# TensorE's order in an attention pair, and keys spread by DMA, in a windowed attention and top-1 expert kernel

### What does this kernel compute?

```python
# x: 8 batches x 512 tokens x 128; 16 heads of 8; a window of 32 keys
x = x + attn(layernorm(x))
#   qkv = x @ W_qkv + b_qkv; scores = q k^T / sqrt(8)
#   masked to 0 <= i - j < 32; softmax; times v; @ W_out + b_out
x = x + ffn(layernorm(x))
#   logits = x @ w_router (8 wide); the best one picks one of 7 experts
#   (or none): out = 2 * prob * (up * silu(gate)) @ down
#   plus a shared expert on every token
```

### Which lines change?

On TensorE, the weighing of the values of the pair before is split into two runs of one tile each, before and after the first subtraction of maxima; the jobs for the next batch (turn of x, or queries; then keys, or values) stand in two places of each pair and are made one batch ahead where it was up to two. ScalarE's evictions follow that order. From batch 2 on, ScalarE evicts the keys once, into `K`, and the sync engine spreads them into `Kx` by 16 DMAs a batch, of 8 rows by 512 elements each, ahead of the value DMAs of that batch; the first scores of the batch wait for them. VectorE's moments of most pairs come one pair later, and GpSimd normalises ahead of a weight split.

```diff
         xs = sb("xs", [P, RING, ROW])
+        K = sb_over("xs", "K", [P, T])
...
+            def spread_keys(n):
+                sp.wait_ge(k_ready, n + 1)
+                sp.wait_ge(s_done, PPB * (n - 1))
+                for g in range(NG):
+                    for h in range(HPG):
+                        r = slice(g * BLK + h * HD, g * BLK + (h + 1) * HD)
+                        sp.dma_start(Kx[r, n % 2, h, BLK:], K[r, :]).then_inc(k_in, 16)
...
             for n in range(B):
+                if n >= 2:
+                    spread_keys(n)
                 for half in range(2):
                     spread_values(n, half)
                     load_or_pad()
                     load_or_pad()
...
                 residual(p)
-                split(p, False)
                 if h == 1 and b + 3 < B:
                     normalise(b + 3)
+                split(p, False)
                 split(p, True)
...
             def evict_k(n, odd):
                 act.wait_ge(k_done, n + 1)
+                if n >= 2:
+                    if n >= 3:
+                        act.wait_ge(k_in, 16 * NH * (n - 2))
+                    nc.scalar.activation(
+                        K[:, :], psB[:, :], ACT.Identity, bias=bqkv_sb[:, 1:2], scale=1.0
+                    ).then_inc(k_ready, 1)
+                    return
                 for h in range(HPG):
...
-            def pair(p, edge=None):
+            def pair(p):
 
                 b, h = divmod(p, PPB)
-                odd = b % 2
+                n, odd = b + 1, (b + 1) % 2
+                if h == 0 and 0 < p and n < B:
+                    evict_xnT(n)
+                if h == 1 and n < B:
+                    evict_q(n, odd, first=n < 2)
                 exponentials(p, 0)
                 exponentials(p, 1)
+                if p == 0:
+                    evict_xnT(n)
+                if h == 0 and n < B:
+                    evict_k(n, odd)
                 if p > 0:
                     evict_proj(p - 1)
...
+                if h == 1 and n < B:
+                    evict_v(n, odd, first=n < 2)
...
                 turn_probs(p, 0)
                 turn_probs(p, 1)
-                if p > 0:
+                if p > 5 * PPB:
+                    moments_after(p - 1)
+                elif p > 1:
+                    moments_after(p - 2)
+                if p == 5 * PPB:
                     moments_after(p - 1)
...
                     pe.wait_ge(k_ready, b + 1)
+                    if b >= 2:
+                        pe.wait_ge(k_in, 16 * NH * (b - 1))
...
-            for p in range(2, NP):
+            for p in range(1, NP):
                 b, h = divmod(p, PPB)
+                n = b + 1
+                weigh_values(p - 1, 0)
+                if n == B:
+                    turn_rows(2 * h)
+                elif h == 0:
+                    turn_x(n)
+                else:
+                    queries(n)
                 shift_scores(p, 0)
-                if h == 0 and b + 1 < B:
-                    values(b + 1)
-                if h == 1 and b + 2 < B:
-                    keys(b + 2)
...
+                weigh_values(p - 1, 1)
                 shift_scores(p, 1)
+                if n == B:
+                    turn_rows(2 * h + 1)
+                elif h == 0:
+                    keys(n)
+                else:
+                    values(n)
                 project(p - 1)
                 if p + 1 < NP:
                     scores(p + 1)
...
-                weigh_values(p)
+            turn_rows(NJ)
+            route_wide()
...
```

More of the change, by code:

```diff
@@ L209, in windowed_attention_top1_moe_kernel @@
         v_in = [sem(f"v_in{h}") for h in range(2)]
+        k_in = sem("k_in")
         s_done, max_done, shifted = sem("s_done"), sem("max_done"), sem("shifted")
@@ L1250, in shift_scores, with weigh_values @@
                 last.then_inc(shifted, 1)
-            def weigh_values(p):
+            def weigh_values(p, t):
                 b, half = divmod(p, PPB)
[L1255 to L1270, removed]
+                if t == 0:
+                    pe.wait_ge(pt_done, (p + 1) * HALVES)
+                    if p > 0:
+                        pe.wait_ge(on_done, p)
+                        pe.wait_ge(proj_ready, p)
+                    pe.wait_ge(v_in[half], 16 * 2 * NJ * b + 16 * 2 * NJ)
+                for hh in range(HPG):
+                    for c in range(2):
+                        for g in range(NG):
+                            at = (((g % GPH) * TPP + t) * HPG + hh) * KEYS + c * BLK
+                            last = mm(
+                                psO[g * BLK : (g + 1) * BLK, t, hh * NJ * VW : (hh + 1) * NJ * VW],
+                                PT[:, g // GPH, at : at + BLK], VD[:, half * TPP + t, c, :, g * HPG + hh, :],
+                                start=(c == 0), stop=(c == 1),
+                            )
+                last.then_inc(pv_done, 1)
             def project(p):
@@ L1403, in _ @@
             scores(1)
-            queries(1)
             keys(1)
[L1406 to L1415, removed]
-            for p in range(2, NP):
-                b, h = divmod(p, PPB)
-                shift_scores(p, 0)
-                if h == 0 and b + 1 < B:
-                    values(b + 1)
-                if h == 1 and b + 2 < B:
-                    keys(b + 2)
-                if p >= NP - 2:
-                    turn_rows(2 * (p - NP + 2) + 1)
-                shift_scores(p, 1)
+            for p in range(1, NP):
+                b, h = divmod(p, PPB)
+                n = b + 1
[6 more added lines that the diff above has]
+                    queries(n)
+                shift_scores(p, 0)
+                weigh_values(p - 1, 1)
+                shift_scores(p, 1)
+                if n == B:
[4 more added lines that the diff above has]
+                    values(n)
                 project(p - 1)
@@ L1428, in _ @@
                     scores(p + 1)
[L1429 to L1439, removed]
-                weigh_values(p)
+            turn_rows(NJ)
+            route_wide()
+            pe.wait_ge(weights_split, 4)
+            pe.wait_ge(shared_in[2], 16)
+            shared_up(0, 0, first=True)
+            for t in range(TPP):
+                weigh_values(NP - 1, t)
             shared_up(0, 1, first=True)
```

### Where does the old version spend its time?

How to read it: one execution, slowest core, us unless ns; L and a number is a source line. 1 busy time by engine, 2 the same in 40 slices (tenths; PEclk the granted TensorE clock), 3 DMA queues, 4 the chain that set the end, 5 groups by cost and what they waited for, 6 DMA issues and landing times. The chain is left out here.

```text
span 359.0 us, 12446 instructions
## 1 busy us (share of the span) xinstructions
PE 313.4 (87%) x5014; PEld 259.5 (72%) x5014; DVE 222.3 (62%) x505; ACT 167.8 (47%) x289; POOL 171.8 (48%) x240
## 2 busy tenths in 40 slices
PE   8968977778787867899599999989999999999980
PEld 8845655556665646589388888868999999999970
DVE  4985777787777878768965333344555555555540
ACT  1656745546364755465332222224555445555430
POOL 6651363645536555749377754462333333333331
PEclk9989999999999999999999999999999999999996
DMA  8974244333334311100012321213222322222200
GB/s 209 353 242 123 57 127 132 105 98 99 101 105 150 104 37 41 24 3 2 0 38 85 112 84 62 83 56 81 69 69 72 78 69 63 68 69 74 74 1 0
DMA packets 40425, 30.66 MB, mean 85 GB/s; under 512 B 5792, under 2 KB 36772, under 8 KB 40370
## 3 DMA queue, kind: packets, MB, share of 16 engines
q1 hardware_dynamic: 36800, 23.17, 23.5%
q0 software_dynamic: 2880, 6.43, 5.1%
q10 hardware_dynamic: 690, 0.26, 0.4%
HBM read 13.72 MB, written 11.95 MB: 72 GB/s over the span
## 5 line engine op out<-in xcount | busy, mean ns | idle before, releaser
L600 POOL DMA_INDIRECT out<-y,tok_u x38 | 37.3, 982 | 72.1 <-DVE y L1159 72.1
L1174 DVE SCALAR_TENSOR_TENSOR Pr<-psS,xs,PT 128x256 f32<-128x256 f32 x76 | 33.3, 480 | 44.7 <-PE psS L1496 44.5
L668 ACT ACTIVATE Pr<-psS 128x1024 f32<-128x1024 f32 x32 | 32.5, 1024 | 28.4 <-PE psS L1246 28.3
L893 DVE STREAM_TRANSPOSE PT<-Pr 128x1024 f32<-128x1024 f32 x32 | 39.3, 1240 | 6.7 <-ACT Pr L668 5.7
L1512 PEld LDWEIGHTS psB<-down_sb,Pr 128*128 128x128 f32 x304 | 39.7, 191 | 4.3 <-issue 1.0
L986 DVE TENSOR_TENSOR hT<-psS,PT 128x512 f32<-128x512 f32 x32 | 22.1, 691 | 32.0 <-PE psO L1394 24.0
L751 ACT ACTIVATE PT<-psS 128x512 f32<-128x512 f32 x32 | 19.1, 598 | 48.2 <-PE psS L1382 37.8
L863 DVE TENSOR_REDUCE row_max<-psS 128x16 fp32r<-128x1024 f32 x32 | 37.7, 1220 | 5.3 <-PE psS L1234 5.2
L1512 PE MATMUL psB<-down_sb,Pr 128*128 x304 | 40.1, 275 | 0.8 <-ACT Pr L787 0.8
L430 POOL TENSOR_TENSOR rows<-rows,proj 128x256 f32<-128x256 f32 x15 | 11.0, 732 | 58.7 <-ACT proj L674 55.5
L1265 PEld LDWEIGHTS psO<-VD,PT 128*32 128x32 f32 x2048 | 21.8, 108 | 13.8 <-issue 13.6
(11 more groups left out here) (197 smaller groups left out, 696.8 us busy)
## 6 DMA issues: line engine op xcount, KB each, us to landing
sorted_rows<-pad_row SPq DMA_DIRECT2D x19, 264.0 KB, 3.6
VD<-V SPq DMA_DIRECT2D x120, 36.0 KB, 2.4
xs<-sorted_rows SPq DMA_DIRECT2D x38, 66.0 KB, 2.0
base<-sorted_rows SPq DMA_DIRECT2D x38, 64.0 KB, 1.8
rows<-in_L_attn_x SPq DMA_DIRECT2D x8, 256.0 KB, 5.7
gate_sb<-in_L_ffn_w_gate SPq DMA_DIRECT2D x1, 1792.0 KB, 10.3
up_sb<-in_L_ffn_w_up SPq DMA_DIRECT2D x1, 1792.0 KB, 14.8
down_sb<-in_L_ffn_w_down SPq DMA_DIRECT2D x7, 256.0 KB, 3.4
```

The costliest lines, as they stand in the source:

```text
L600: pool.indirect_dma_start(out=out_list, out_offset=bass.IndirectOffsetOnAxis(tok_u[:, r : r + 1], 0), in_=y[:, r, :], in_offset=None, boun ...
L668: nc.scalar.activation(Pr[:, half, :], psS[:, half, :], ACT.Exp, scale=SCALE).then_inc(exp_done, 1)
L893: nc.vector.transpose(PT[:, half, :], Pr[:, half, :]).then_inc(pt_done, 1)
L1174: nc.vector.scalar_tensor_tensor(out=hs[:, r % 2, h], in0=psS[:, r % 2, h], scalar=xs[:, q, GATE : GATE + 1], in1=sg[:, r % 2, h], op0=ALU ...
```

### How fast was the old version?

| what | us |
|---|---|
| median of 3 runs (360.4 to 362.64) | 362.62 |
| the profiled execution: time, and span of its trace | 360.74, 359.0 |
| TensorE busy, VectorE busy, ScalarE busy, GpSimd busy | 313.4, 222.3, 167.8, 171.8 |
| start of scores, pairs 8 and 10 (one batch) | 85.88, 102.46 |
| VectorE in a pair beside maxima and turns of probabilities: reciprocal, divisions, turn of heads, moments | 0.36, 0.49, 0.45, 0.44 |
| the sync queue's waits for semaphores from 60 to 130 | 2.2 |
| end of TensorE's last weighing of values | 154.25 |

### Faster or slower?

The edit cost 16.5% of the run time.

| | before | after |
|---|---|---|
| median, us (10 runs each) | 361.82 (357.99 to 362.64) | 420.71 (419.68 to 427.23) |
| ratio, 95% interval | | 1.1646 [1.1608, 1.1685] |
| profiled execution: time, span | 360.74, 359.0 | 424.81, 422.8 |
| end of TensorE's last weighing of values | 154.25 | 218.10 |
| from there to the end of the span | 204.75 | 204.7 |

What follows compares the result with a forecast made beforehand. The prediction took the full sync engine's DMA issues as the bound: 15.8 + 10.2 = 26.0 us a batch, batch 7's scores 58 us later, about 2 given back, so 362.6 + 56 = 419 us, between 402 and 434.

Steps and rivals of the forecast that it cites:

- An issue costs 0.60 to 0.64 us whatever its size, so 16 of them 10.2 us.: Sync engine, each batch: DMAs issue one after another, and 16 added key DMAs at 0.64 us take 10.2 us.
- A batch takes the 15.8 us of issues that the queue had before and 10.2 of keys, 26.0 us; batch 7 takes 24.: Attention loop: sync issues set the batch at 26.0 us, against 16.6 before; batch 7, without pad writes before it, some 24.
- The keys of batch 2 are issued from 52.3 us on and land 2.4 us after the last issue, so its scores begin at 65 and batch 7's at 193.: Start of batches 2 to 7: keys issued by 62.5 us; batch 7's scores begin 58 us later than at 134.6.
- The last two pairs give back 2 us.: End of attention: the last two pairs are shorter and give back about 2 of the 58 us.
- What comes after moves as a whole.: Rest of the kernel after attention: only shifted, so 362.6 + 56 = 419 us.
- The time, 419 us.: Whole kernel: 419 us, between 402 and 434; chance of being slower by over 1% 0.95.
- By itself the new order would shorten a pair to 7.1 us, until VectorE is full; with a queue that keeps up, 347 us.: Attention pairs, 8.3 us: VectorE's 6.7 us, 7.1 with gaps; other side, 13 pairs 1.2 us shorter; faster by over 1% 0.04.

### Why was the prediction right?

The main cause: the 16 key DMAs added to each of six batches took 10.8 us of the sync engine's time, and that engine was full already, since it waited only 2.2 us from 60 to 130 us before the change. Attention then ran at its pace: 27.2 us a batch instead of 16.6, and TensorE waited 72.8 us for keys between 60 and 200 us. With four evictions put back in the new order the kernel took 357.8 us; with the key DMAs alone in the old order it took 421.1; with four issues for the same bytes 374.0; with sixteen issues for 1/32 of the bytes 418.5; the change itself took 420.7. The time that the issues take of one full engine explains all four: 357.8 us and six blocks of 10.8 make 422.6, near the three times with sixteen issues, and 357.8 and six blocks of 2.47 make 372.6, near 374.0.

The steps of the prediction:

- *An issue costs 0.60 to 0.64 us whatever its size, so 16 of them 10.2 us.* Right, and a little short: 16 issues took 10.8 us with 8 rows of 2 KB each, and 10.8 us with 8 rows of 64 bytes.
- *A batch takes the 15.8 us of issues that the queue had before and 10.2 of keys, 26.0 us; batch 7 takes 24.* Between the first scores of batches 2 and 6 a batch took 27.7 us, and batch 7 took 25.2, 27.2 on average. Of the difference 0.6 us lies in the key block and the rest in the values and pads. The traced execution overstates it: it took 424.81 us, 4.1 above the median, and in the run with small key DMAs (418.5 us) a batch took 26.1 on average.
- *The keys of batch 2 are issued from 52.3 us on and land 2.4 us after the last issue, so its scores begin at 65 and batch 7's at 193.* The block began at 49.76, and the scores 1.6 us after its end, at 62.20; batch 7's began at 198.06. So two terms were off in opposite directions, 2.8 us too late at the start and 7.9 too short over five batches. That the sum came so near owes something to luck.
- *The last two pairs give back 2 us.* They did not: from batch 7's first scores to the end of the last weighing are 218.10 - 198.06 = 20.0 us, where it was 154.25 - 134.56 = 19.7.
- *What comes after moves as a whole.* Right: 204.7 us after, 204.75 before.
- *The time, 419 us.* The median came to 420.71 us. It rose by 58.9 us, where 56 were forecast.
- *By itself the new order would shorten a pair to 7.1 us, until VectorE is full; with a queue that keeps up, 347 us.* This term was mis-sized, without weight in the sum. With the key DMAs taken out the pairs took 7.9 us against 8.1, and the kernel 357.8 us. The prediction counted VectorE's work and took its waits as gone. It also overlooked its own reading of the queue: 15.8 us of values and pads in a batch, of two pairs, leave no pair much below 7.9 us, even where key issues cost nothing. In the trace of the kernel without key DMAs the sync queue waits only 2.1 us from 60 to 130 us. VectorE waits more there for the weighed values than before (11.3 us in nine times against 7.2 in eight), and the second run of weighing comes only after the first subtraction. TensorE also waits 4.8 us in that stretch for ScalarE to copy the projection, which stands behind the four key evictions of 2.78 us. Which of these three holds the pair is not shown: the two waits are read from the trace, and no run took either of them or the value DMAs away.

The lower granted clock came with the waits and is not the cause. After the wait of 12.29 us for keys the scores of a pair took 2.46 us, in the next pair 1.54 us. The mean granted clock from 100 to 120 us was 0.75 of full speed, between the two levels of 1.2 and 2.4 GHz, with TensorE idle for 12.3 us of it; before the change it was 1.00 there, and with the four evictions put back it was 1.00 again. In the windows (us, busy time of each engine with its instructions, granted clock, DMA share, GB/s), the changed kernel first, then the one before:

```profile
100.00:120.00 20.00, 7.71 (x240) 5.47 (x226) 6.57 (x13) 3.49 (x5) 7.09 (x10) 0.75 0.24 60
```

```profile
100.00:120.00 20.00, 15.62 (x515) 11.51 (x521) 16.41 (x27) 12.58 (x18) 10.39 (x16) 1.00 0.40 116
```

A slower TensorE could hardly hold up the sync queue, which waited for it only 2.3 us of 140. The DMA engines' busy share fell from 0.40 to 0.24 as well: the transfers were not what was full.

The Trainium skill's page "DMA: Bandwidth & Descriptors", section "Issuing engines are not separate DMA queues", says that starting DMAs from several engines saves only the sequencer's time to initiate them, usually small beside the DMA itself. The runs agree on what is saved: with ScalarE as the issuer of the keys the time fell by 24 us, from 420.7 to 396.8, and the sync queue was no longer full. They do not agree that this time is small here: 16 issues took 10.8 us one after another, while the scores that needed them began 1.6 us after the last, and the measurement decides. The same page's section "Rules for kernel authors" tells the kernel's author to put many small transfers together into one large transfer. The run with four issues in place of sixteen, 46.7 us faster, agrees.

### What carries over to other kernels?

Before work moves from a compute engine to DMA, count the issues on the engine that will send them: add their durations over one turn of the loop and compare the sum with the loop. A queue whose waits are near zero is full (here 2.2 us of 70), though the table of busy engines does not show it. Here a DMA of 512 bytes cost its issuer as much as one of 16 KB, so sixteen issues of 0.67 us were a bad exchange for three evictions of 0.7 us. Fewer issues took back 46.7 us of the loss and another issuer 24, but neither reached the time of the four evictions: the other issuer must have room for the whole block, and ScalarE had not.

### What was not expected of the hardware?

The issue block did not depend on the bytes: 10.77 us for 16 DMAs of 512 bytes each, and 10.77 for 16 of 16 KB. ScalarE took 10.97 us for the same 16, and for 10.76 us of that did no other work; so in this kernel a DMA issue took ScalarE's time just as a computation does, at 0.69 us apiece about the price of one eviction of 128x512 elements (0.68 us).
